# One exp for two decay heads, tanh for the sigmoid, and VectorE reciprocals in the last chunk

**Profile.** How to read it: one execution, slowest core, us unless ns; L and a number is a source line. 1 busy time by engine, 2 the same in 40 slices (tenths; PEclk the granted TensorE clock), 3 DMA queues, 4 the chain that set the end, 5 groups by cost and what they waited for, 6 DMA issues and landing times.

```text
span 657.0 us, 14956 instructions; the slowest of 8 cores (654.5 to 657.0 us)
## 1 busy us (share of the span) xinstructions
PE 592.6 (90%) x5154; PEld 245.9 (37%) x5154; DVE 330.8 (50%) x658; ACT 441.6 (67%) x694; POOL 71.2 (11%) x153
## 2 busy tenths in 40 slices
PE   1888988899999999999999999999999999999873
PEld 0444433343333333333333333434433443444331
DVE  5458778764665433253362224444554545354454
ACT  2223333335677668878878888897988878887760
POOL 3101100101001100001010000101000010100004
PEclk9999989999999999999999999999999999999997
DMA  7999613230000000006015011212222252110003
GB/s 192 158 212 208 114 25 61 60 83 16 18 17 18 17 1 1 1 2 113 18 31 102 1 33 38 84 51 83 68 67 67 67 196 75 60 42 13 3 1 129
DMA packets 27262, 41.88 MB, mean 64 GB/s; under 512 B 16692, under 2 KB 16694, under 8 KB 26678
## 3 DMA queue, kind: packets, MB, share of 16 engines
q1 hardware_dynamic: 24880, 29.63, 16.2%
q0 software_dynamic: 2016, 11.03, 10.4%
q10 hardware_dynamic: 294, 0.27, 0.1%
HBM read 39.89 MB, written 8.39 MB: 73 GB/s over the span
## 4 chain that ended last, share of the span: by engine, by line
PE 69%; DVE 14%; issue 8%; ACT 5%; DMA 2%; DVEq 1%; ACTq 0%; SPq 0%
PE psF L392 38%; PE psO L509 15%; PE psS L485 12%; PE psS L490 4%; DVE rot L707 2%; DVE rot L712 2%; DVE oc L792 2%; DVE oc L791 1%; ACT P L618 1%; DMA QO<-x 1%; ACT P L614 1%; ACT oc L598 1%; DMA tgT<-tg 1%; PE psF L393 1%; DVE QO L801 1%
## 5 line engine op out<-in xcount | busy, mean ns | idle before, releaser
L614 ACT ACTIVATE P<-psS,biast 128x512 bf16<-128x512 f32 (+3 forms) x320 | 179.4, 623 | 29.1 <-PE psS L490 26.5
L618 ACT ACTIVATE P<-psS,biasc 128x1024 bf16<-128x1024 f32 (+3 forms) x160 | 154.4, 982 | 38.9 <-PE psS L485 38.2
L392 PE MATMUL psF<-xnT,wqk 128*64 128x512 bf16 x512 | 140.1, 396 | 5.2 <-DVE KT L708 3.3
L393 PE MATMUL psF<-xnT,wqk 128*64 128x512 bf16 x512 | 140.3, 397 | 0.0
L485 PE MATMUL psS<-QO,KT 64*128 64x512 bf16 (+3 forms) x640 | 114.5, 354 | 10.0 <-ACT P L618 5.4
L509 PE MATMUL psO<-P,VA 128*64 128x512 bf16 (+3 forms) x640 | 112.9, 348 | 10.1 <-DVE oc L791 10.1
L509 PE MATMUL psO<-P,ones 128*64 128x512 bf16 (+3 forms) x640 | 112.9, 348 | 2.3 <-DVE oc L792 1.9
L876 POOL TENSOR_SCALAR_AFFINE_SELECT P<-P 128x256 bf16<-128x256 bf16 x128 | 54.4, 425 | 546.6 <-ACT P L614 286.0
L485 PEld LDWEIGHTS psS<-QO,KT 64*128 64x128 bf16 x640 | 31.7, 92 | 119.5 <-issue 116.6
L392 PEld LDWEIGHTS psF<-xnT,wqk 128*64 128x64 bf16 x512 | 48.0, 112 | 69.7 <-issue 44.2
L392 PE MATMUL psF<-wqk,xnT 128*64 128x512 bf16 x256 | 70.4, 384 | 3.7 <-DVE wv L736 2.3
(11 more groups left out here) (95 smaller groups left out, 696.6 us busy)
## 6 DMA issues: line engine op xcount, KB each, us to landing
wv<-x SPq DMA_DIRECT2D x12, 512.0 KB, 3.8
y<-wv SPq DMA_DIRECT2D x24, 256.0 KB, 2.1
QO<-x SPq DMA_DIRECT2D x8, 512.0 KB, 7.2
KT<-x SPq DMA_DIRECT2D x8, 512.0 KB, 7.7
wqk<-w_qk POOLq DMA_DIRECT2D x8, 512.0 KB, 22.3
wv<-w_v POOLq DMA_DIRECT2D x2, 1024.0 KB, 24.9
wqk<-w_ffT POOLq DMA_DIRECT2D x1, 2048.0 KB, 16.2
wqk<-w_o POOLq DMA_DIRECT2D x1, 2048.0 KB, 16.0
```

What stands on the lines that cost most here:

```text
L392: tensor.matmul(out[0:64, :], weights[:, 0:64], moving, start=start, stop=stop)
L393: return tensor.matmul(out[64:128, :], weights[:, 64:128], moving, start=start, stop=stop)
L614: ac = scalar.activation(dst[:, k, pre:512], src[:, k, pre:512], AF.Exp, bias=biast[:, b:b + 1], scale=0.125)
L618: scalar.activation(dst[:, :, pre:512], src[:, :, pre:512], AF.Exp, bias=biasc[:, 0:1], scale=0.125).then_inc(a_exp, 1)
```

**Timings so far.**

| measure | value |
|---|---|
| time, median of 3 | 658.49 us (657.95 to 713.46) |
| the profiled execution | 658.52 us, span of its slowest core 657.0 us |
| TensorE matmul (PE) busy | 592.6 us, 90% |
| ScalarE (ACT) busy | 441.6 us, 67% |
| VectorE (DVE) busy | 330.8 us, 50% |
| GpSimd (POOL) busy | 71.2 us, 11% |
| mean granted TensorE clock, all cores | 0.985 to 0.989 |

**Computes.**

```python
xn = _layernorm(x, axis=-1)
# attention: q and k are rotated on the heads of PI_BITS
decay = -e * abs(pos[:, None] - pos[None, :]) / xi[:, None, None]   # e = 1 on odd heads
scores = einsum('bhqd,bhkd->bhqk', q, k) * dh ** (-0.5) + decay + causal
s = (softmax(scores) @ v) @ w_o
# feed-forward: gated low-rank experts added to a dense layer
gate = softmax(xn @ gate_w.T)
base = xn @ weight.T
g = _silu(base + (1 / 16) * einsum('ne,eor,ner->no', gate, lora_V, t))
x = x + s * g
```

**Modification.** The bias of the decay pairs, whole, comes from one matmul of the same shape as before. The rows of its weights (onex) hold key position and 1/xi, and those of its moving tensor (ramp) the query position, both split into parts that bf16 holds exactly or nearly. The exp of a decay step then has a constant bias, and one instruction does both heads. VectorE builds the weights in `tables`, now ahead of the first eviction, and the broadcast matmul in psO is gone. For the sigmoid the "f" tile is halved when psF is emptied, ScalarE takes one tanh of it, and VectorE multiplies by (1 + tanh). For the eight denominators from the last pair of the third chunk to the last but one of the fourth, VectorE takes the reciprocal in four parts, in steps 1 to 4 of the next pair, and multiplies in step 5. A logarithm of a single column is added near ScalarE's start and after its last step.

```diff
-    iota = 128.0 * (np.arange(16)[None, :] - 12) + np.arange(128)[:, None] - (CW - 1)
-    c["c_iota"] = iota.astype(np.float32)
-    row = 8.0 * (CW - 1 - np.arange(CW, dtype=np.float64)).reshape(1, CW)
-    c["c_row"] = row.astype(ml_dtypes.bfloat16)
+    part = np.zeros((128, 130), dtype=np.float32)
+    for k in range(2):
+        part[64 * k:64 * k + 3, 0:128] = np.arange(128)
+        part[64 * k + 3:64 * k + 9, 0:128] = -1.0
+        for r in range(9):
+            part[64 * k + r, 128] = -1.0 if r % 3 >= 1 else 0.0
+            part[64 * k + r, 129] = -1.0 if r % 3 == 2 else 0.0
+    c["c_part"] = part
+    x = np.arange(RAMP) - 384
+    ramp = np.ones((9, RAMP))
+    ramp[3:6] = 16 * (x // 16)
+    ramp[6:9] = x % 16
+    c["c_ramp"] = ramp.astype(ml_dtypes.bfloat16)
     inv_freq = 10000.0 ** (-(np.arange(0, DH, 2, dtype=np.float64) / DH))
     theta = pos[None, :] * inv_freq[:, None]
...
+    d["logxi"] = np.ascontiguousarray(np.repeat(
+        np.stack([lx[[PAIRS[p][k] for p in range(1, NPAIR, 2)]] for k in range(2)]), 64, axis=0))
     return d
...
-            ops += [(n, first + 2)] * 3
+            ops += [(n, first + 2)]
         elif UNITS[n][0] == "g":
...
+def reciprocal_on_dve(m):
+    return 8 * NC - 9 <= m < 8 * NC - 1
+
+
+def a_recs(m):
+
+    return m + 1 if m < 8 * NC - 9 else 8 * NC - 8
+
+
+INV_AT = (1, 2, 3, 4)
+NORM_T = 5
+
+
 def diag_before(c, p, t):
...
-        tensor.wait_ge(v_const, 1)
-        tensor.wait_ge(a_invxi, 1)
-        tensor.matmul(psO[:, 512:528], ones1[:], invxi[:], start=True, stop=True).then_inc(pe_bc, 1)
...
             if t == 0:
-                    tensor.wait_ge(v_tab, 2)
+                    tensor.wait_ge(v_tab, 6)
...
                                        onex[rows, 128 * (p // 2):128 * (p // 2) + 128],
-                                       posrow[rows, pre:512], start=False, stop=True)
+                                       ramp[rows, x + pre:x + 512], start=False, stop=True)
...
     def scalar_program(scalar):
-        scalar.dma_start(invxi[:], logxi_h).then_inc(d_const, 16)
-        scalar.dma_start(iota[:], c_iota).then_inc(d_const, 16)
+        scalar.dma_start(invxi[:], logxi_h).then_inc(d_logxi, 16)
         scalar.wait_ge(v_const, 1)
+        scalar.activation(gst[:, 3:4], onec[:], AF.Ln, bias=zeroc[:, 0:1], scale=1.0)
+        scalar.dma_start(part[:], c_part).then_inc(d_rows, 16)
         for k in range(2):
-            scalar.dma_start(posrow[64 * k:64 * k + 1, :], c_row).then_inc(d_const, 16)
+            scalar.dma_start(ramp[64 * k:64 * k + 9, :], c_ramp).then_inc(d_const, 16)
         scalar.dma_start(trig[:], c_trig[:, 0:2 * CW]).then_inc(d_trig, 16)
...
+            if i == 0:
+                scalar.wait_ge(d_logxi, 16)
+                scalar.activation(invxi[:], invxi[:], AF.Exp, bias=zeroc[:, 0:1],
+                                  scale=-1.0).then_inc(a_invxi, 1)
             if i >= 1:
                 copy_transposed(i - 1)
         copy_transposed(3)
-        scalar.wait_ge(d_const, 64)
-        scalar.activation(invxi[:], invxi[:], AF.Exp, bias=zeroc[0:1, 0:1],
-                          scale=-1.0).then_inc(a_invxi, 1)
         def gate_exp(j):
...
                     scalar.wait_ge(v_fill, UNIT_AT["f", j, k] + 1)
-                    scalar.activation(sg, ff_buf(j)[:, 512 * k:512 * k + 512], AF.Exp,
-                                      bias=zeroc[:, 0:1], scale=-1.0).then_inc(a_sg, 1)
-                    yield
-                    scalar.wait_ge(a_sg, 2 * nff + 1)
-                    scalar.activation(sg, sg, AF.Ln, bias=onec[:, 0:1], scale=1.0).then_inc(a_sg, 1)
-                    yield
-                    scalar.wait_ge(a_sg, 2 * nff + 2)
-                    scalar.activation(sg, sg, AF.Exp, bias=zeroc[:, 0:1],
-                                      scale=-1.0).then_inc(a_sig, 1)
+                    scalar.activation(sg, ff_buf(j)[:, 512 * k:512 * k + 512], AF.Tanh,
+                                      bias=zeroc[:, 0:1], scale=1.0).then_inc(a_sig, 1)
                     nff += 1
                     yield
...
             den = oc[:, 512:1024]
-            scalar.wait_ge(a_den, m + 1)
+            scalar.wait_ge(a_den, a_recs(m))
             scalar.activation(den, den, AF.Exp, bias=zeroc[:, 0:1], scale=-1.0).then_inc(a_rec, 1)
 
...
-            if pair_is_decay(p):
-                m = t - 4 * c + 12
-                for k in range(2):
-                    b = 16 * (p - 1 + k) + m
-                    ac = scalar.activation(dst[:, k, pre:512], src[:, k, pre:512], AF.Exp,
-                                           bias=biast[:, b:b + 1], scale=0.125)
-                ac.then_inc(a_exp, 1)
-            else:
-                scalar.activation(dst[:, :, pre:512], src[:, :, pre:512], AF.Exp,
-                                  bias=biasc[:, 0:1], scale=0.125).then_inc(a_exp, 1)
-            if t == 1 and s > 1:
+            scalar.activation(dst[:, :, pre:512], src[:, :, pre:512], AF.Exp,
+                              bias=biasc[:, 0:1], scale=0.125).then_inc(a_exp, 1)
+            if t == 1 and s > 1 and not reciprocal_on_dve(NPAIR * c + p - 1):
                 log_den(NPAIR * c + p - 1)
-            if t == 2 and s > 2:
+            if t == 2 and s > 2 and not reciprocal_on_dve(NPAIR * c + p - 1):
                 inverse_den(NPAIR * c + p - 1)
             if s - 1 in NORM_AT:
...
+        scalar.activation(gst[:, 3:4], onec[:], AF.Ln, bias=zeroc[:, 0:1], scale=1.0)
         log_den(NPAIR * NC - 1)
...
         vector.memset(ident[:], 1.0)
-        vector.memset(ones1[:], 1.0).then_inc(v_const, 1)
+        vector.memset(ramp[:], 0.0).then_inc(v_const, 1)
 
         def tables():
-            vector.wait_ge(v_const, 1)
-            vector.wait_ge(pe_bc, 1)
-            vector.tensor_copy(invxib[:], psO[:, 512:528]).then_inc(v_tab, 1)
-            vector.wait_ge(v_tab, 1)
-            for p in range(1, NPAIR, 2):
-                for k in range(2):
-                    h = PAIRS[p][k]
-                    lo = 16 * (p - 1 + k)
-                    vector.tensor_scalar(biast[:, lo:lo + 16], iota[:],
-                                         invxib[:, h:h + 1], -M0, ALU.mult, ALU.add)
-                    last = vector.tensor_copy(
-                        onex[64 * k:64 * k + 1, 128 * (p // 2):128 * (p // 2) + 128],
-                        invxib[64 * k:64 * k + 1, h:h + 1].to_broadcast([1, 128]))
-            last.then_inc(v_tab, 1)
+
+            f = sig[:, 0:512]
+            high = P[:, 3072:3584]
+            vector.wait_ge(a_invxi, 1)
+            vector.wait_ge(d_rows, 16)
+            for j in range(4):
+                pr = vector.tensor_scalar(f[:, 128 * j:128 * j + 128], part[:, 0:128],
+                                          invxi[:, j:j + 1], 8.0, ALU.mult, ALU.mult)
+            pr.then_inc(v_tab, 1)
+            for cut in range(2):
+                vector.wait_ge(v_tab, 2 * cut + 1)
+                vector.tensor_copy(high, f).then_inc(v_tab, 1)
+                vector.wait_ge(v_tab, 2 * cut + 2)
+                vector.scalar_tensor_tensor(f, high, part[:, 128 + cut:129 + cut], f,
+                                            ALU.mult, ALU.add).then_inc(v_tab, 1)
+            vector.wait_ge(v_tab, 5)
+            vector.wait_ge(d_const, 32)
+            vector.tensor_copy(onex[:], f).then_inc(v_tab, 1)
 
         def statistics(i):
...
+                vector.tensor_scalar(ff_buf(i)[:, 512 * k:512 * k + 512], src, 0.5, None,
+                                     ALU.mult).then_inc(v_fill, 1)
             elif i >= 12:
                 u = ff_buf(i)[:, 512 * k:512 * k + 512]
...
                 vector.wait_ge(a_sig, nff + 1)
-                vector.tensor_tensor(u, u, sg, ALU.mult).then_inc(v_ff, 1)
+                vector.scalar_tensor_tensor(u, sg, onec[:, 0:1], u, ALU.add,
+                                            ALU.mult).then_inc(v_ff, 1)
                 nff += 1
...
+        def reciprocals(m, part):
+            lo = 512 + 128 * part
+            vector.wait_ge(v_oc, 2 * m + 2)
+            vector.reciprocal(oc[:, lo:lo + 128], oc[:, lo:lo + 128]).then_inc(v_rec, 1)
+
         def normalize(m):
             lo = (m // NPAIR) * 4096 + (m % NPAIR) * 512
-            vector.wait_ge(a_rec, m + 1)
+            if reciprocal_on_dve(m):
+                vector.wait_ge(v_rec, 4 * (m - (8 * NC - 9)) + 4)
+            else:
+                vector.wait_ge(a_rec, a_recs(m))
             out = oc[:, 0:512]
...
+        tables()
         for n in range(FIRST_UNITS):
-            if n == 1:
-                tables()
             evict(n, *todo[n])
         finished = handled = FIRST_UNITS
...
+            if t in INV_AT and reciprocal_on_dve(NPAIR * c + p - 1) and s > 3:
+                reciprocals(NPAIR * c + p - 1, INV_AT.index(t))
+            if t == (NORM_T if reciprocal_on_dve(NPAIR * c + p - 1) else 3) and s > 3:
                 normalize(NPAIR * c + p - 1)
```

(49 more changed lines are left out.)

**Predicted.** TensorE was taken as the bound, with only its waits recoverable. Gains of 6, 3, 0.7 and about 1 us, less 2 to 3 us for VectorE, were summed to 8 us: 650.5 us, 8 times in 10 between 643 and 657.5.

**Outcome.** The kernel now needs 1.4% less time.

The changed kernel takes 649.38 us (648.81 to 650.11), against 658.49 us for the kernel before in the same session. The ratio is 0.986, with a 95% interval of 0.9848 to 0.9871: 9.1 us faster, clear of noise and under 2%. Some executions, of the kernel before too, ran on half of the cores at a lower granted clock and took 25 us or more longer; all times and ratios here leave them out (with its one such execution counted, the kernel before has a median of 658.79 us, and the gain reads 9.4 us). The profiled execution's slowest core has a span of 647.2 us.

The account below looks back on a forecast made before the run.

Parts of the forecast that it names:

- Its frame: Whole kernel: TensorE bounds it, 592.6 us of a 657.0 us span, and only TensorE's waits can be given back.
- the unload of the sums: TensorE's 10.1 us of waits there: 3 us back, where VectorE queues behind a sigmoid that ScalarE has not finished.
- VectorE's reciprocals: Last chunk: 32 of 128x128 at an assumed 1 us, with late evictions for TensorE; 2 to 3 us lost again.
- ScalarE's saving: Decay exps at most some 45 us; last chunk's sigmoids 46 us and logarithm-exp pairs 11 us; ScalarE already has room.
- The waits on the exps: TensorE's waits of 5.4 and 3.3 us on exps: 6 us expected back.
- The start: First projection, which follows the removed broadcast matmul: 0.7 us back.
- The new tables: Some 4 us of VectorE work, said to lie under the first projection.
- The last pair and the tail: At the end, the product of the last feed-forward tiles waits less: about 1 us beyond 2.8 us already counted.
- The slow side: ScalarE: tanh and exp share no table, 82 us of loads, about 680 us; slower by over 2% given 0.05.
- The rival's mechanism: Each of 32 tanh brings two table loads of about 1.3 us on ScalarE, which stalls TensorE at each.
- The reload ahead of the final logarithm: Kernel's end: the table reload for the logarithm lies in ScalarE's idle time before it.

**Why the prediction was right, and which of its steps were not.**

The prediction was 650.5 us, a gain of 8 us; measured were 649.38 us and a gain of 9.1. Its frame held: TensorE is the bound, its work did not change, and what came back was mostly its waits. The sum was met in part by luck: 3 us that it counted on the unload of the sums did not come, and the 2 to 3 us that it charged for VectorE's reciprocals did not have to be paid.

The main cause of the gain is the tanh. With the three-pass sigmoid put back alone the kernel took 654.5 us, 5.1 us more than the changed one. The tanh helps by shortening the chain between the engines' queues, and not by taking load off ScalarE. With 64 passes on a spare tile added in the places of the two per tile that were saved, 46 us of ScalarE, the kernel took 649.6 to 650.1 us. With no work added but each tanh moved to the place of the old third pass, it took 651.8 us. The old order made ScalarE wait for VectorE's product two tiles back, with the attention's exps behind it in its queue (idle for 2.98 us at once in the last pair).

Almost all of this (4.8 us, in the profiled executions) lies in the last pair, the last of the 32 stretches of one head pair and one chunk. It takes 36.0 us with three passes and 31.2 us with the tanh. 3.0 us of this are TensorE's waits on exps (1.9 us with the tanh only moved, 0.5 us with only the load added, none in the changed kernel), and 1.7 us are clock: the same 258 matmuls are busy 31.5 us at a mean granted clock of 0.95 and 29.75 us at 1.00. In the kernel before, with 2.8 us of such waits, the clock fell there on 2 of 8 cores and not on all. So 3.8 us is a better estimate than 5.1 of what the tanh is worth to the kernel before (5.1 less 1.7 on six cores of eight).

Point by point:

- ScalarE's saving was put at 102 us (45 from the exps, 46 from the sigmoid, 11 from denominators). The engine's busy time fell by 63.9 us. The exps were mis-sized: mean durations of neighbouring passes were added, but they overlap. By busy time, 333.8 us for both kinds before and 309.2 after, the saving is 24.6 us. None of this was on the path, so the time did not suffer from it.
- The waits on the exps were to give back 6 of 8.7 us. They gave 5.0 (3.7 us are left), 4.8 of them in the last chunk.
- The waits on the unload of psO, the copy of the sums at the end of each pair, were to give back 3 of 10.1 us, because VectorE stands behind an unfinished sigmoid. This step failed: 10.5 us remain. 8.4 of the 10.1 us lay between 60 and 200 us, where no sigmoid is computed yet. Asking for the waits by stretch would have shown it.
- The start was to give 0.7 us by the broadcast matmul. The first projection starts 1.4 us earlier as a mean of the cores. 0.6 us are the matmul's: the projection came 12.0 to 12.2 us after VectorE began the statistics of the second tile of x on every core before, and 11.4 to 11.5 us after on every core now. The other 0.8 us are that second tile itself, whose statistics begin at 8.65 us instead of 9.45 us (means of 8 cores). The change also delays the issue of the 256 KB load of the rotation table from 3.5 to 6.8 us, behind a longer memset and a table load; that this is what let x through was not tried.
- The new tables (some 4 us of VectorE) were to lie under the first projection. They cost TensorE nothing: 3.7 us of passes end at 23.7 us on core 3, ahead of the first eviction at 25.3 us. Not counted was what the old ones cost: they stood between VectorE's first two evictions, and TensorE waited 0.75 us for the second of these in the mean of the cores. That wait is gone.
- The last pair and the tail were to give 1 us beyond the 2.8 us of waits counted, since the last feed-forward product would wait less. The last pair fell by 3.3 us and the tail, from the final logarithm to the end, by 0.8 us, so the size was right, but the named reason was not what gave it. In the last pair 2.8 us are the exps' waits and 0.4 us the clock on two of eight cores. Of the tail, 0.2 us come before VectorE's last addition and 0.6 us behind it, while the last output tiles are stored (3.7 us before, 3.1 us after, as means). TensorE's clock does not explain the tail: in the changed kernel the output matmuls of three cores took 0.63 us in place of 0.38 us (a granted clock of 0.51, near 1.2 GHz, between 635 and 640 us on one of them), and those cores' tails, 15.8 to 16.2 us, are those of the other five, 15.8 to 16.1 us. What shortened the stores is open.
- VectorE was to give 2 to 3 us back for the reciprocals. Their size was right (an assumed 1 us, measured 0.94), the cost was not there. With the denominators of the last chunk returned to ScalarE the time rose by 10.9 us, and TensorE's waits on evictions of feed-forward tiles were 2.3 us with reciprocals and without.
- The merged exp, which the title of the change puts first, is worth 1.2 to 1.6 us: with two exps per decay step again the kernel took 650.6 us. With the three-pass sigmoid in place the intervals do not resolve it (ratios to the kernel before of 0.9941 merged and 0.9942 split); there a clock that fell on all 8 cores with merged exps and on 2 of 8 with split ones hides a loss of about the same size.
- The slow side, tanh and exp in different tables, did not come. The last chunk has two table loads for 32 tanh. The Trainium skill, page "ScalarE: Activation LUTs", section "Table sets: the hidden batching unit", lists tanh in the set of exp, and exp with the logarithm in another; the trace agrees. The rival's mechanism was real all the same. With the denominators' logarithms between the tanh, 15 loads of 1.28 us stood between the passes from 385 to 640 us, TensorE waited 10.6 us for exps between 400 and 605 us, and the kernel took 660.2 us, the worst of all and 2 us more than the kernel before. That is why the reciprocals on VectorE belong to the tanh: without them the change loses.
- The reload ahead of the final logarithm was to be hidden. It was: loaded at 628.52 us, for a logarithm that could start only at 631.39 us.

What stays open: 3 to 4 us remain when both the merged exp and the tanh are undone (654.8 us against 658.1). In the mean of the cores 1.8 us of it are there when the first projection starts and 1.5 us come in the last chunk ahead of its last pair, which fits the denominators' 11 us off ScalarE, but neither was run alone.

**What to carry to other kernels.**

An engine with idle time can still hold the kernel if a cross-engine wait stands in its queue ahead of urgent work: look at what the idle time before an instruction waited for, and count passes in a dependent chain before counting their load. Cut a wait by stretch before crediting a change with it. Before a function is replaced, list all functions that share the engine in that stretch, as one from another table set can cost more than the replacement saves. Before two runs are compared to a microsecond, compare the granted clock of the stretch in which they differ: it was worth 1.7 us in the last pair here.

**What was not expected of the hardware.**

- A pause can cost more than its length. In the last pair of the kernel with three-pass sigmoids, TensorE of core 1 was busy 0.41 of 2 us from 616 us on and 1.25 of the next 2 us; from 620 to 622 us it ran 12 matmuls at a granted clock of 0.50 (1.2 GHz), where about 20 are usual at 1.00 (2.4 GHz), and by 624 us it was back at 1.00. All 8 cores lost clock there. In the kernel before, with the same waits a little later, two of 8 cores did (0.63 and 0.52 in the two stretches of 2 us from 626 us on core 0), and six stayed at 1.00.
- A table load costs 1283 ns and little else. With tanh and denominators both on ScalarE, the load ends and the next pass starts 0.01 to 0.02 us later:

```profile
418.63 1.28 ACT L609 ACT_TABLE_LOAD   x1 [1.03 <-DVE oc L805]
419.92 0.72 ACT L609 ACTIVATE oc<-oc,zeroc 128x512 f32<-128x512 f32 x1
...
422.27 1.28 ACT L595 ACT_TABLE_LOAD   x1
423.57 0.72 ACT L595 ACTIVATE rot<-wv,zeroc 128x512 f32<-128x512 f32 x1
```

The Trainium skill, "ScalarE: Activation LUTs", section "What ACT_TABLE_LOAD costs", has the same 1283 ns and adds a drain of about 1380 ns per switch. No gap of that size stands on either side of these loads; the measurement decides, and the price here is 1.3 us.
- A reciprocal of 128x128 f32 on VectorE takes 0.94 us, one of 128x1 0.16 us: about 6 ns for each further column, worked out from the two, against 0.69 us for a copy of 128x512.
- Two passes on ScalarE in a row overlap by about 0.1 us: 621 ns twice appears as 1.12 us of busy time per step.
